# Batch 0's expert choice moved behind the last pair's division, and the last batch's result made by row tiles in four PSUM banks

## The chip, the cores and the metric

The kernel runs on one core of one Trainium2 chip. The metric is the device time of one execution in microseconds (us). The core's engines are TensorE (PE: matmuls, and transposes by matmul), VectorE (DVE), ScalarE (ACT), GpSimd (POOL) and SyncE (SP, which here issues all DMAs). Each works through its own queue in program order, and they meet only at semaphores.

## The reference, cut to what matters

A decoder block over x of 4 batches x 512 tokens x 128 channels, in float32: a 16-head causal self-attention with a pruning mask, a 4-head cross-attention, and a feed-forward in which each token takes one of 8 experts. The part around the change:

```
y = softmax(att) @ v                                   # 16 heads; the kernel multiplies by 1/sum behind "@ v"
x = x + y @ W_proj.T + b_proj
...
logits = h @ Wr.T                                      # h = layernorm(x)
expert_idx = argmax(softmax(logits))
inter = sum_e (expert_idx == e) * gelu(h @ W1[e] + b1[e])
y = inter @ Wo + bo + h
out = (y - mean(y)) * rsqrt(var(y) + eps) * gamma + beta
x = x + out
```

## The kernel before, in words

Every engine's order is written out by hand in one function per engine; P = 128, NT = 4 row tiles of 128 tokens, C = 128 channels. Three stages follow each other.

**Attention.** 64 heads (4 batches x 16) are taken as 32 pairs `p` (L1069 on PE, L1472 on DVE, L721 on ACT, L513 on POOL). For a pair, PE turns the probabilities (`transpose_probs`, `transpose_rest`, L870), ACT copies them out of PSUM (`probT`, L662), DVE takes the reciprocals of the row sums (`invert`, L1284), POOL spreads them over columns (`inv_cols`, L415), PE turns those (`spread_inverse`, L900), ACT copies them (`inv_wide`, L668), PE multiplies with the values (`values`, L849), DVE multiplies by the reciprocals (`scale_values`, L1290), and PE projects (`project_out`, L859). In each pair, the scores of the next are already made between these steps; the last pair, p = 31, has no next one (`ahead` is false), and so little other work. Behind it ACT copies the projection out (L676), PE turns it (L921) and DVE adds it to x (L1295).

**Side work of batch 0.** In the last batch's eight pairs (p = 24 to 31, `n` = 0, 2, ... 14) batch 0's cross-attention and expert choice are slipped in: a step on PE ahead of the values (`side_step(p, n)`, all in bank 4), a step on DVE (`side_middle(n)`) and one at the pair's end (`side_end(n)`). At n = 12 `side_end` runs `route_pick` (L1388 to L1400: seven small operations on a 128x32 tile, each waiting for the one before, and three that write `pick3`), which ends the choice of the expert. In the next pair, n = 14 and p = 31, PE turns `pick3` into masks (`mask`, L1034), and DVE copies these to `maskT16` (L1458).

**Feed-forward.** Batch after batch: the masks are spread to all rows (L1103), 8 experts x 4 column groups x 3 matmuls follow (L1128 to L1130) with a mask product on DVE for each expert (L1406, L1407), then four Gelus on ACT (L752). `down()` (L1136) is the last product: for each of four column groups `i` it waits for that group's Gelu and does four matmuls, one for each row tile, into the four parts of bank 7; only the sixteenth tells DVE. Batches 0 to 2 have theirs beside the next batch's experts. For the last batch all that follows is alone: `down_out` (L1419) adds the residual on 128x512, `result_moments` (L1187, L1190) takes mean and variance of four row tiles, POOL raises the variances to -0.5 (`power`, L366 and L367), `result` subtracts and scales (L1524, four times), multiplies by the root and adds x (L1532, four times), and SP writes the batch with one DMA of 256 KB (L348). `own(...)` on DVE makes the engine wait for its own instruction.

Of the kernel before, what the change touches and what calls it, by code (L numbers as in the profile page):

```python
# [55 lines left out]
def program(nc, a, out):  # L56
    with ExitStack() as ctx:  # L57
# [3 lines left out]
        def sem(name):  # L61
            return ctx.enter_context(nc.semaphore(name))
# [206 lines left out]
        res_ready = sem("res_ready")  # L269
        res_free = sem("res_free")  # L270
        pick_own = [sem(f"pick_own{t}") for t in range(NT)]

# [35 lines left out]

        LAST = HEADS - H
        BACKWARD = tuple(reversed(range(NT)))  # L310

# [23 lines left out]
        def _(sp):  # L335
# [8 lines left out]
            sp.sem_inc(res_free, 1)  # L344
            with sp.Fori(0, B) as b:
                sp.wait_ge(res_ready, 1)
                sp.sem_inc(res_ready, -1)
                sp.dma_start(out[bass.ds(b, 1), :, :].rearrange("o (t p) c -> p (o t) c", p=P),  # L348
                             res[:, :, :]).then_inc(stored, 16)
                sp.wait_ge(stored, 16)  # L350
                sp.sem_inc(stored, -16)
                sp.sem_inc(res_free, 1)

        @block.gpsimd
        def _(pool):
# [210 lines left out]
            power(RESULT, FFN_EPS)  # L566
            power(RESULT, FFN_EPS)

# [201 lines left out]
        def _(pe):  # L770
# [298 lines left out]
            for p in range(PAIRS_ALL):  # L1069
# [13 lines left out]
                if n == 0 and b:  # L1083
                    attention_rows(b - 1)
                if 2 * p >= LAST:
                    pe.wait_ge(tr_read, 5 * p + 4)
                    side_step(p, n)
                values(p)
                if part_of(2 * p + 1) < PARTS:
                    pe.wait_ge(ib_read, p + 1)  # L1090
                    project(part_of(2 * p + 1))
# [80 lines left out]
            experts({}, None)  # L1172
            down()

        @block.vector
        def _(dve):
# [284 lines left out]
            def side_end(n):  # L1461
# [5 lines left out]
                if n == 8:  # L1467
                    route_norm(0)
                if n == 12:
                    route_pick()  # L1470

            for p in range(PAIRS_ALL):  # L1472
# [3 lines left out]
                if pruning:  # L1476
                    pick_best()
                invert(p)
                if ahead:
                    biased(p + 1, ORDER[0:2])  # L1480
# [9 lines left out]
                if 2 * p >= LAST:  # L1490
                    side_middle(n)
                if 2 * p == LAST - 2:
# [6 lines left out]
                if n == ROUNDS - 1 and b + 1 < B:  # L1499
                    prune_wait((1, 0))  # L1500
                    mark_dropped((1, 0), marked)
                scale_values(p)
                if ahead:
                    biased(p + 1, ORDER[4:8])
# [71 lines left out]
            start_result()  # L1576
            down_out()
            result_moments()
            result(row_of(B - 1))

# [37 lines left out]
```

## Time and profile before

| | before |
|---|---|
| median of 3 runs | 605.57 us (604.7 to 608.4) |
| the profiled execution | 604.56 us, its span 602.9 us |
| PE busy | 555.1 us (92% of the span), 3320 instructions |
| DVE busy | 451.0 us (75%), 1628 instructions |
| ACT busy | 356.0 us (59%) |
| POOL busy | 250.9 us (42%) |
| DMA | 7.58 MB, 3.8% of the 16 engines' time |

The span runs from the first to the last instruction; 1.7 us of the time lie around it. PE is the busiest engine. The last attention pair ends at about 457 us of the span, and the feed-forward fills the rest. A PE matmul of 32-bit data is two instructions in the records. "Busy" overlaps: the ends of matmuls are modelled, and a row of several instructions shows the time from its first start to its last end.

### The profile page before, as it was taken

The page shows a single profiled execution, that of the slowest core. Times are in us where ns is not written, and L with a number is a line of the kernel's source. Part 1 is how long each engine was busy: PE and PEld are TensorE (multiplying, and loading weights), DVE is VectorE, ACT ScalarE, POOL GpSimd, SP SyncE. Part 2 cuts the span into 40 slices and gives each one's busy share as a digit, 9 for nine tenths or more (in the row PEclk, how much of TensorE's full clock was granted, in tenths as well). Part 3 has the DMA queues.
Part 4 walks back from the last instruction along what each step waited for, and adds up shares of the span by engine and source line. Part 5 has one row for each costly group of instructions (what it writes and reads, how often), then busy time and mean ns, then how long its engine had stood idle before and what let it go on. Part 6 is the DMA issues. An engine that isn't in the chain of part 4 may idle for free. (4 is left out here: it accounts for less than half of the span.)

```text
span 602.9 us, 11008 instructions
## 1 busy us (share of the span) xinstructions
PE 555.1 (92%) x3320; PEld 371.2 (62%) x3320; DVE 451.0 (75%) x1628; ACT 356.0 (59%) x916; POOL 250.9 (42%) x365
## 2 busy tenths in 40 slices
PE   2899769999999999999999999998878999999994
PEld 0555545566666666666666666665555777877673
DVE  3799989999679999679999756555635748577542
ACT  1465468878878878878888877877660031311201
POOL 2447556663563443563443466557641211202000
PEclk9899979999999999999999999999988999999998
DMA  8200000000000000000000000000000000000000
GB/s 287 102 1 2 1 1 2 1 2 1 2 1 2 2 1 2 1 2 1 1 2 1 2 1 2 1 2 1 1 2 0 1 2 18 1 1 17 2 17 18
DMA packets 4426, 7.58 MB, mean 13 GB/s; under 512 B 601, under 2 KB 3193, under 8 KB 4114
## 3 DMA queue, kind: packets, MB, share of 16 engines
q1 hardware_dynamic: 4370, 6.90, 3.4%
q8 instruction: 27, 0.44, 0.3%
q14 instruction: 29, 0.24, 0.1%
HBM read 5.85 MB, written 1.05 MB: 11 GB/s over the span
## 5 line engine op out<-in xcount | busy, mean ns | idle before, releaser
L657 ACT ACTIVATE prob<-neg,low 128x384 f32<-128x384 f32 (+3 forms) x256 | 140.8, 555 | 20.2 <-DVE low L1277 20.2
L1235 DVE MATCH_REPLACE8 work<-best,work 128x131 f32<-128x131 f32 (+1 forms) x208 | 97.6, 481 | 0.0
L870 PE MATMUL bank<-ident,prob 128*128 128x128 f32 x640 | 87.3, 276 | 9.3 <-DVE low L1277 5.6
L1227 DVE MAX8 best<-work 128x8 f32<-128x131 f32 (+1 forms) x208 | 89.0, 485 | 4.9 <-POOL work L407 4.6
L870 PEld LDWEIGHTS bank<-ident,prob 128*128 128x128 f32 x640 | 74.9, 142 | 23.7 <-DVE low L1277 6.1
L662 ACT COPY probT<-bank 128x512 f32<-128x512 f32 x160 | 87.0, 586 | 1.4 <-PE bank L870 1.4
L390 POOL TENSOR_TENSOR qkl<-qk,qkh 128x512 fp32r<-128x512 f32 x64 | 82.1, 1284 | 11.6 <-POOLq L360 10.5
L421 POOL CAST qkh<-qk 128x512 fp32r<-128x512 f32 x64 | 39.2, 613 | 113.7 <-ACT qk L617 113.7
L849 PE MATMUL bank<-probT,VP 128*64 128x128 f32 (+3 forms) x512 | 76.6, 442 | 0.0
L1277 DVE CUSTOM_DVE_ANT_0 neg<-bank,room 128x512 f32<-128x512 f32 (+3 forms) x128 | 55.9, 484 | 24.7 <-PE bank L837 24.7
L1277 DVE CUSTOM_DVE_ANT_0 neg<-bank,bias 128x512 f32<-128x512 f32 (+3 forms) x128 | 55.6, 482 | 12.0 <-PE bank L837 9.8
L837 PE MATMUL bank<-qkh 64*128 64x512 f32 (+3 forms) x256 | 51.5, 399 | 6.0 <-DVE low L1277 3.4
L849 PEld LDWEIGHTS bank<-probT,VP 128*64 128x64 f32 x512 | 31.9, 137 | 35.6 <-issue 34.2
L657 ACT ACTIVATION_READ_ACCUMULATOR prob<-neg,low 128x1 f32 x256 | 48.9, 191 | 0.0
L366 POOL TENSOR_SCALAR rstd<-mv 128x4 f32<-128x4 f32 x16 | 3.8, 235 | 108.1 <-POOLq L365 108.1
L415 POOL COPY inv_cols<-inv 128x512 f32<-128x512 f32 x32 | 19.5, 610 | 59.2 <-DVE inv L1284 51.1
L837 PEld LDWEIGHTS bank<-qkh 64*128 64x128 f32 x256 | 24.1, 185 | 29.6 <-issue 17.8
L837 PE MATMUL bank<-qkl,qkh 64*128 64x512 f32 (+3 forms) x256 | 41.5, 320 | 0.0
L837 PE MATMUL bank<-qkh,qkl 64*128 64x512 f32 (+3 forms) x256 | 41.4, 319 | 0.0
L859 PE MATMUL bank<-room,w_proj 128*128 128x512 f32 x64 | 36.0, 645 | 2.2 <-DVE room L1290 2.2
L617 ACT ACTIVATE qk<-bank,bq_neg 128x512 f32<-128x512 f32 x32 | 22.0, 687 | 26.2 <-PE bank L813 26.1
L668 ACT COPY inv_wide<-bank 128x512 f32<-128x512 f32 x32 | 18.8, 586 | 27.4 <-PE bank L900 27.4
(204 smaller groups left out, 1112.4 us busy)
## 6 DMA issues: line engine op xcount, KB each, us to landing
w<-in_w SPq DMA_DIRECT2D x1, 2048.0 KB
x<-in_x SPq DMA_DIRECT2D x4, 256.0 KB, 6.0
w_in<-in_w_in SPq DMA_DIRECT2D x1, 1024.0 KB, 5.7
out<-bias SPq DMA_DIRECT2D x4, 256.0 KB, 2.3
w_proj<-in_w_proj SPq DMA_DIRECT2D x1, 512.0 KB
w_in<-in_w_v SPq DMA_DIRECT2D x1, 512.0 KB
w<-in_w SPq DMA_DIRECT2D x1, 256.0 KB
xwq<-in_xwq SPq DMA_DIRECT2D x1, 64.0 KB
```

Of the source, the lines that this page charges most:

```text
L390: return nc.gpsimd.tensor_tensor(low_, full, high.bitcast(F32), ALU.subtract)
L421: own(nc.gpsimd.tensor_copy(qkh[i][:, part, :], qk[:, part, :]))
L617: activation(qk[:, part, :], bank[7][:, :], ACT.Identity, scale=scale, bias=bias_).then_inc(qk_read, 1)
L657: activation(tile(prob[h], t), tile(neg[h], t), ACT.Exp, scale=-1.0, bias=low[h][:, t:t + 1], accum_out=total[:, t, h:h + 1]).then_inc(exp ...
L662: copy(probT[:, m, :], bank[4 if m % 2 else 3][:, :]).then_inc(tr_read, 1)
L837: ins = mm(score_tile(p, h, t), q_[i][s, 0, tok(t)], k_[i][s, 1, 0:W[t]], start=(n == 0), stop=(n == 2))
L849: last = mm(bank[5][h * HD:(h + 1) * HD, k * P:T], VP[half % 2][:, k, c], probT_cols(k, h), start=(k == 0), stop=(k == 2))
L859: ins = mm(bank[6][:, :], w_proj[:, pair, :], y, start=(pair == 0), stop=(pair == PAIRS - 1))
L870: ins = nc.tensor.transpose(to[:, first + (t - k) * P:first + (t - k + 1) * P], prob[h][:, QOFF[t] + k * P:QOFF[t] + (k + 1) * P], ident[: ...
L1227: v.max(best[:, t, :], row).then_inc(pick_own[t], 1)
L1235: v.match_replace(row, best[:, t, :], row, MARK).then_inc(pick_own[t], 1)
L1277: v.tensor_tensor_reduce(out=tile(neg[h], t), in0=score_tile(p, h, t), in1=tile(bias[b % 2], t), scale=1.0, scalar=3.0e38, op0=ALU.add, op ...
```

## The change

Two places are edited.

**The last pair (p = 31).** DVE's `route_pick` goes from the end of pair 30 to behind `invert(31)`. PE's mask transposes go from ahead of `values(31)` to behind them, and DVE's copy of the masks goes behind `scale_values(31)`. No instruction is added or removed.

**The last batch's result.** PE's sixteen last matmuls are put in another order: it waits for all four Gelus, then takes row tile after row tile, each with its four column groups, into a bank of its own (7, 6, 0, 1), and tells DVE after each. DVE runs add, statistics, mean and variance, and the subtraction for each row tile alone, each step waiting for the one before; behind the fourth tile come the four last products, each with its own signal to SP. POOL's power runs once for each tile on 128x1 in place of once on 128x4. SP's loop stops one batch earlier, and the last batch goes out in four DMAs of 64 KB.

```diff
--- before
+++ after
@@ -268,6 +268,11 @@
         res_ready = sem("res_ready")
         res_free = sem("res_free")
+        last_mm = sem("last_mm")
+        last_var = sem("last_var")
+        last_rstd = sem("last_rstd")
+        last_own = sem("last_own")
+        last_ready = sem("last_ready")
         pick_own = [sem(f"pick_own{t}") for t in range(NT)]
 
@@ -307,6 +312,7 @@
 
         LAST = HEADS - H
+        LAST_BANKS = (7, 6, 0, 1)
         BACKWARD = tuple(reversed(range(NT)))
 
@@ -342,7 +348,7 @@
                 sp.dma_start(dst, src).then_inc(load_rest, 16)
             sp.sem_inc(res_free, 1)
-            with sp.Fori(0, B) as b:
+            with sp.Fori(0, B - 1) as b:
                 sp.wait_ge(res_ready, 1)
                 sp.sem_inc(res_ready, -1)
@@ -350,6 +356,10 @@
                 sp.sem_inc(stored, -16)
                 sp.sem_inc(res_free, 1)
+            for t in range(NT):
+                sp.wait_ge(last_ready, t + 1)
+                sp.dma_start(out[B - 1, tok(t), :], res[:, t, :]).then_inc(stored, 16)
+            sp.wait_ge(stored, 16 * NT)
 
         @block.gpsimd
@@ -564,7 +574,11 @@
                 attend_side(b, False)
             power(RESULT, FFN_EPS)
-            power(RESULT, FFN_EPS)
+            for t in range(NT):
+                pool.wait_ge(last_var, t + 1)
+                own(nc.gpsimd.tensor_scalar(rstd[:, RESULT, t:t + 1], mv[:, RESULT, t, 1:2], FFN_EPS, None, ALU.add))
+                nc.gpsimd.tensor_tensor(rstd[:, RESULT, t:t + 1], rstd[:, RESULT, t:t + 1], halfpow[:, t:t + 1],
+                                        ALU.pow).then_inc(last_rstd, 1)
 
         @block.scalar
@@ -1082,10 +1096,12 @@
                 if n == 0 and b:
                     attention_rows(b - 1)
-                if 2 * p >= LAST:
+                if 2 * p >= LAST and ahead:
                     pe.wait_ge(tr_read, 5 * p + 4)
                     side_step(p, n)
                 values(p)
+                if not ahead:
+                    side_step(p, n)
                 if part_of(2 * p + 1) < PARTS:
                     pe.wait_ge(ib_read, p + 1)
@@ -1170,7 +1186,12 @@
             experts_start()
             experts({}, None)
-            down()
+            pe.wait_ge(gelu_done, NF)
+            for t in range(NT):
+                for i in range(NF):
+                    last = mm(bank[LAST_BANKS[t]][:, 0:C], interT[:, i, tok(t)], w2[:, i, :], start=(i == 0),
+                              stop=(i == NF - 1))
+                last.then_inc(last_mm, 1)
 
         @block.vector
@@ -1466,8 +1487,6 @@
                 if n == 8:
                     route_norm(0)
-                if n == 12:
-                    route_pick()
 
             for p in range(PAIRS_ALL):
@@ -1476,6 +1495,8 @@
                     pick_best()
                 invert(p)
+                if not ahead:
+                    route_pick()
                 if ahead:
                     biased(p + 1, ORDER[0:2])
@@ -1488,7 +1509,8 @@
                     attention_add(b - 1)
                 if 2 * p >= LAST:
-                    side_middle(n)
+                    if ahead:
+                        side_middle(n)
                 if 2 * p == LAST - 2:
                     moments(row_of(1), 1)
@@ -1500,6 +1522,8 @@
                     mark_dropped((1, 0), marked)
                 scale_values(p)
+                if not ahead:
+                    side_middle(n)
                 if ahead:
                     biased(p + 1, ORDER[4:8])
@@ -1574,9 +1598,25 @@
             expert_inputs(4, E)
             start_result()
-            down_out()
-            result_moments()
-            result(row_of(B - 1))
+
+            def last_step(ins, n):
+
+                ins.then_inc(last_own, 1)
+                dve.wait_ge(last_own, n)
+
+            dve.wait_ge(beta_added, 1)
+            for t in range(NT):
+                dve.wait_ge(last_mm, t + 1)
+                last_step(v.tensor_tensor(res[:, t, :], bank[LAST_BANKS[t]][:, 0:C], res[:, t, :], ALU.add), 3 * t + 1)
+                last_step(v.bn_stats(stats[:, RESULT * NT + t, :], res[:, t, :]), 3 * t + 2)
+                v.bn_aggr(mv[:, RESULT, t, :], stats[:, RESULT * NT + t, :]).then_inc(last_var, 1)
+                dve.wait_ge(last_var, t + 1)
+                last_step(v.scalar_tensor_tensor(out=res[:, t, :], in0=res[:, t, :], scalar=mv[:, RESULT, t, 0:1],
+                                                 in1=wide[:, 3, :], op0=ALU.subtract, op1=ALU.mult), 3 * t + 3)
+            for t in range(NT):
+                dve.wait_ge(last_rstd, t + 1)
+                v.scalar_tensor_tensor(out=res[:, t, :], in0=res[:, t, :], scalar=rstd[:, RESULT, t:t + 1],
+                                       in1=row_of(B - 1)(t), op0=ALU.mult, op1=ALU.add).then_inc(last_ready, 1)
```

PE in the last pair, before: the transposes of the reciprocals (L900), the last probabilities (L870), the masks (`pick`, L1034), the values (L849) and the projection (L859).

```order
L870 MATMUL bank<-ident,prob 128x128 x16
L900 MATMUL bank<-ident,inv_cols 128x128 x4
L870 MATMUL bank<-ident,prob 128x128 x4
L1034 MATMUL bank<-ident,pick 24x128 x4
L849 MATMUL bank<-probT,VP 64x512 x2
L849 MATMUL bank<-probT,VP 64x384 x2
L849 MATMUL bank<-probT,VP 64x128 x2
L849 MATMUL bank<-probT,VP 64x256 x2
L859 MATMUL bank<-room,w_proj 128x512
```

The same place now, where line numbers are 14 higher (the masks are L1048):

```order
L884 MATMUL bank<-ident,prob 128x128 x16
L914 MATMUL bank<-ident,inv_cols 128x128 x4
L884 MATMUL bank<-ident,prob 128x128 x4
L863 MATMUL bank<-probT,VP 64x512 x2
L863 MATMUL bank<-probT,VP 64x384 x2
L863 MATMUL bank<-probT,VP 64x128 x2
L863 MATMUL bank<-probT,VP 64x256 x2
L1048 MATMUL bank<-ident,pick 24x128 x4
L873 MATMUL bank<-room,w_proj 128x512
```

The four mask transposes have moved from ahead of the values to between the values and the projection.

DVE in the last pair, before: `route_pick` (L1391 to L1399), then the reciprocals of the row sums (L1284), the masks' copy (L1458) and the product with the reciprocals (L1290).

```order
L1391 TENSOR_REDUCE lsum<-lg 128x4
L1392 RECIPROCAL lsum<-lsum 128x4
...
L1397 TENSOR_REDUCE lmax<-pick 128x4
L1399 TENSOR_TENSOR pick<-pick,lmax 128x4x8 x3
L1284 RECIPROCAL inv<-total 128x8
L1458 CAST maskT<-bank 24x512
L1424 MEMSET side_mark 128x1
L1290 TENSOR_TENSOR room<-bank,inv_wide 128x512
```

And now (21 lines further down):

```order
L1305 RECIPROCAL inv<-total 128x8
L1412 TENSOR_REDUCE lsum<-lg 128x4
L1413 RECIPROCAL lsum<-lsum 128x4
...
L1418 TENSOR_REDUCE lmax<-pick 128x4
L1420 TENSOR_TENSOR pick<-pick,lmax 128x4x8 x3
L1311 TENSOR_TENSOR room<-bank,inv_wide 128x512
L1479 CAST maskT<-bank 24x512
L1445 MEMSET side_mark 128x1
```

The reciprocals of the sums are now first, and the masks' copy last.

DVE at the program's end, before:

```order
L1419 TENSOR_TENSOR bias<-bank,bias 128x512
L1187 BN_STATS stats<-bias 128x6 x4
L1190 BN_AGGR mv<-stats 128x2 x4
L1519 MEMSET mark 128x1
L1524 SCALAR_TENSOR_TENSOR bias<-bias,mv,wide 128x128 x4
L1532 SCALAR_TENSOR_TENSOR bias<-bias,rstd,x 128x128 x4
```

And now (the first four rows come four times, once for each row tile; `bias` is `res` by its buffer):

```order
L1610 TENSOR_TENSOR bias<-bank,bias 128x128
L1611 BN_STATS stats<-bias 128x6
L1612 BN_AGGR mv<-stats 128x2
L1614 SCALAR_TENSOR_TENSOR bias<-bias,mv,wide 128x128
...
L1618 SCALAR_TENSOR_TENSOR bias<-bias,rstd,x 128x128 x4
```

Where four instructions of a kind followed each other with one wait for all, sixteen single ones now stand, each behind the one whose output it reads.

## Rows read from the trace of the kernel before

**Rows 1.** Timeline, PE, last pair: start us, us, instructions [idle before <-releaser].

```profile
445.56 1.06 PE L870 MATMUL bank<-ident,prob 128*128 128x128 f32 x8 [0.92 <-ACT probT L662]
448.53 0.79 PE L900 MATMUL bank<-ident,inv_cols 128*128 128x128 f32 x4 [1.90 <-POOL inv_cols L415]
449.11 1.06 PE L870 MATMUL bank<-ident,prob 128*128 128x128 f32 x4
449.97 1.06 PE L1034 MATMUL bank<-ident,pick 128*24 128x128 f32 x4
450.96 3.03 PE L849 MATMUL bank<-probT,VP 128*64 128x512 f32 x16
454.79 0.70 PE L859 MATMUL bank<-room,w_proj 128*128 128x512 f32 x1 [0.80 <-DVE room L1290]
```

**Rows 2.** Timeline, DVE, the same stretch.

```profile
444.58 0.19 DVE L1391 TENSOR_REDUCE lsum<-lg 128x4 f32<-128x32 f32 x1 [1.26 <-DVEq L1390]
...
447.29 0.40 DVE L1399 TENSOR_TENSOR pick<-pick,lmax 128x32 f32<-128x32 f32 x3
447.60 0.20 DVE L1284 RECIPROCAL inv<-total 128x8 f32<-128x8 f32 x1
...
454.04 0.69 DVE L1290 TENSOR_TENSOR room<-bank,inv_wide 128x512 f32<-128x512 f32 x1 [2.18 <-PE bank L849]
```

**Rows 3.** Timeline, ACT and then POOL, the same stretch.

```profile
446.23 1.07 ACT L662 COPY probT<-bank 128x512 f32<-128x512 f32 x2 [0.33 <-PE bank L870]
...
447.86 0.61 POOL L415 COPY inv_cols<-inv 128x512 f32<-128x512 f32 x1 [8.12 <-POOLq L488]
```

**Rows 4.** Windows: stretch, length, PE busy (instructions), granted clock, DMA share, GB/s.

```profile
449.00:452.00 3.00, 3.00 (x14) 0.50 0.00 0
...
459.50:462.40 2.90, 2.90 (x9) 0.50 0.00 0
463.00:590.00 127.00, 126.45 (x618) 1.00 0.03 7
```

**Rows 5.** Timeline, POOL and DVE, the second batch's `route_pick`.

```profile
485.84 1.29 POOL L390 TENSOR_TENSOR qkh<-w_in,qkh 128x512 fp32r<-128x512 f32 x1 [9.15 <-POOLq L488]
485.95 1.23 DVE L1393 TENSOR_TENSOR lg<-lg,lsum 128x32 f32<-128x32 f32 x1
```

**Rows 6.** Timeline, all engines, the program's end.

```profile
588.81 2.67 ACT L752 ACTIVATE room<-bank 128x512 f32<-128x512 f32 x4 [27.77 <-ACTq L751]
...
590.60 3.73 PE L1142 MATMUL bank<-w,room 128*128 128x128 f32 x32
594.48 0.69 DVE L1419 TENSOR_TENSOR bias<-bank,bias 128x512 f32<-128x512 f32 x1 [10.21 <-DVEq L1418]
595.32 0.87 DVE L1187 BATCH_NORM_STATS2 stats<-bias 128x6 f32<-128x128 f32 x4
596.34 0.38 DVE L1190 BATCH_NORM_AGGREGATE mv<-stats 128x2 f32<-128x6 f32 x4
...
597.32 1.08 POOL L367 TENSOR_TENSOR rstd<-rstd,halfpow 128x4 f32<-128x4 f32 x1 [0.18 <-POOLq L360]
598.66 1.14 DVE L1532 SCALAR_TENSOR_TENSOR bias<-bias,rstd,x 128x128 f32<-128x128 f32 x4 [0.63 <-DVEq L1530]
600.04 0.37 SPq L348 DMA_DIRECT2D out<-bias  x1
```

**Rows 7.** Line L1532: count, duration ns min/median/max, first and last start.

```profile
L1532 DVE SCALAR_TENSOR_TENSOR bias<-bias,rstd,x x16: 344/345/353, 506.8 to 599.5; 128x128 f32<-128x128 f32 x16
```

**Rows 8.** Windows, the last DMA: stretch, length, clock, DMA share, GB/s.

```profile
600.90:602.00 1.10, 0.50 0.89 238
```

**Rows 9.** Timeline, SP at the start: two loads of 64 KB.

```profile
6.93 0.44 SPq L343 DMA_DIRECT2D xwq<-in_xwq  x1
7.42 0.45 SPq L343 DMA_DIRECT2D xwo<-in_xwo  x1
```

**Rows 10.** Timeline, DVE: the longest wait inside the first `route_pick`.

```profile
445.94 0.19 DVE L1394 TENSOR_REDUCE lmax<-lg 128x4 f32<-128x32 f32 x1 [0.50 <-DVEq L1183]
```

## The prediction

> **What bounds the kernel now.** I read four views of the profile of before: the timelines of PE, DVE, ACT and POOL around the last pair; the granted clock in windows; the timeline of the last 15 us; and the rows that price single instructions. Between the two edited places, from 463 to 590 us, PE is busy 126.45 of 127.00 us [rows 4]. So whatever the first place gives arrives 130 us later undiminished, and nothing else in between matters.
>
> *First place.* PE ends its transposes at 446.62 and stands for 1.90 us until 448.53, released by POOL's `inv_cols` [rows 1]. POOL made that from 447.86, right behind DVE's reciprocal at 447.60 [rows 2, 3]. DVE had spent 444.58 to 447.69 on the expert choice, which stands ahead of the reciprocal in its queue [rows 2]. Then PE turns the masks, 449.97 to 450.96, ahead of the values, which end at 453.99; DVE multiplies at 454.04, and the projection starts at 454.79 [rows 1, 2]. From 449 to 452 the clock is at its low level, 0.50 or 1.2 GHz, behind 1.90 us of standing and little but transposes; from 459.5 to 462.4 it is so again [rows 1, 4].
>
> *Second place.* The sixteen matmuls run from 590.60 to 594.33, then one chain has no cover: add 594.48, statistics 595.32, variance 596.34, POOL's power to 598.40, last products 598.66 to 599.80, DMA issue 600.04, end of the span 602.9 [rows 6]. From the matmuls' end that is 8.6 us.
>
> **The change part by part: the last pair.** The choice's first step, at 444.58, waits for an exponential that ACT does behind the pair's last ones, so the row sums are complete before it [rows 2]. The reciprocal then starts at about 444.4 in place of 447.60, and `inv_cols` ends 0.87 us behind its start (447.60 to 448.47 before [rows 2, 3]), at 445.3. PE is free of its transposes at 446.4 to 446.6, so the 1.90 us of standing vanish; the reciprocals' transposes start at about 446.45 instead of 448.53: **-2.1 us**. The next transposes need ACT's third copy of the probabilities, the first of the two from 446.23 [rows 3], which is over by about 446.8: no new wait. The masks leave the front of the values: 449.97 to 450.96, **-1.0 us**. They now stand between values and projection, where PE waited 0.80 us for DVE anyway [rows 1]; at the full clock they need half of 0.99, so they cost nothing there. If the clock stays up, the transposes at 449.11 (0.86 to the next start) fall to 0.43 and the values from 3.03 to about 2.3 (their first 1.4 us ran at half speed): **-1.1 us**. I take this as the likelier half, since PE would stand only 0.92 us there and reach the values, real products, at about 447.4.
>
> The price is on DVE: the expert choice now runs from 444.6 beside POOL, which after `inv_cols` goes straight into its 128x512 work (the low part of `hn`, the last expert's weights, beta): three subtractions or additions of 1.29 us each [rows 5] with casts between them. In the second batch's choice L1393, 0.19 us long when POOL rests, took 1.23 us and ended just as POOL's L390 did [rows 5]. The quiet chain is 3.1 us; masks are wanted at 449.8, so the cover is 2.1 us. One or two such holds (1.0 us each) are hidden, a third is not. I charge **+0.4 us**; the bounds are 0 and 1.5. `scale_values` and the mask transposes are what is queued behind, on DVE and PE. The masks' copy, 0.68 us, is still over before attention's last transposes need bank 4 and the add: nothing. ACT's order is untouched. POOL's last weights come about 3 us sooner. Sum of the first place: -2.1 - 1.0 - 1.1 + 0.4 = **-3.8 us**.
>
> The Trainium skill ("SBUF — State Buffer", Who interferes with whom) states that a DVE instruction with two SBUF inputs and a GpSimd instruction that reads SBUF exclude each other for a whole instruction. By it five of the choice's last steps could each be held, which speaks against this order; the row of L1393 agrees. If every one lost, the masks would come about 1.5 us late, and the first place would give -2.3 -0.4 = -2.7 us instead of -3.8.
>
> **The result by row tiles.** PE now waits for all four Gelus, which end at 591.48 [rows 6]: it starts at about 591.57, 0.97 us later than now, standing for what was covered. A row tile takes a quarter of 3.73, 0.93 us, and the first is there at about 592.65; DVE starts at 592.8, 1.7 us sooner than 594.48. But its chain by tile is longer. For one tile: add 0.29 (between 0.19 for 128x32 and 0.69 for 128x512 [rows 2, 6]), statistics 0.28 (0.87 for four that overlap), variance 0.15 (0.38 for four), subtraction 0.35 (its sister L1532 [rows 7]), and four gaps of 0.15 (595.17 to 595.32 [rows 6]): **1.67 us**, more than PE's 0.93. So DVE bounds: the fourth tile starts at 597.8, its variance ends at 598.8, its subtraction at 599.3. The first product can then start at 599.45 and end at 599.8, exactly when the last one ends now. The others follow by 0.27; the fourth waits for its own root. Four columns take 1.68 us from variance (596.72) to the power's end (598.40); one column costs at most that, and at least 0.8 if the power itself (1.08) were almost free. It ends at 599.6 to 600.5, the fourth product at 600.6 to 601.1.
>
> The DMAs: the first issue is 0.24 behind its product as now, at 600.05. SP needs 0.49 from issue to issue for 64 KB [rows 9], so the fourth goes at 601.5, by then ready. From issue to the end of the span now is 2.86 us, of which about 1.0 is the transfer of 256 KB at 238 GB/s [rows 6, 8]; a quarter of the bytes saves 0.75: end at 601.5 + 2.1 = 603.6, against 602.9. That is +0.7 us. The gap of 0.15 holds a decrement of the semaphore that the new steps lack; at 0.13, sixteen gaps give 0.3 back. I take **+0.4 us**. If the gap were nothing, the end would come 2.4 us sooner: -1.7. If it were 0.50, as once within the choice [rows 10], 16 x 0.35 = 5.6 us later: +6.3.
>
> Sum: -3.8 + 0.4 = **-3.4 us** on the profiled execution's own 604.56: 601.2. The median of the runs is 605.57; that execution lay 1.0 below it, within the spread of 604.7 to 608.4. I split the difference: **601.7 us**, 0.6% faster than the median.
>
> **The rivals.**
> *The clock falls all the same.* For: transposes still come first, and the second fall at 459.5 came behind a busy PE. Then the values run 1.5 us at full speed and 1.7 at half, the masks take 0.99 against 0.80, and the projection loses 0.4: the first place gives about -2.7 us. Time 602.8. Chance 0.25.
> *The choice is late.* POOL holds it at nearly every step; price 1.1 us more than charged: 602.8. Against: half its steps read one operand, and POOL rests for 0.2 between two of its own. Chance 0.12.
> *Both falls vanish.* The second stretch was at least 2.9 us at half speed with PE busy throughout [rows 4], and cost half of that, 1.5. All that follows comes earlier: 600.2. For: the same matmuls meet it 4 us earlier. Against: the small mask products that precede it are unchanged. Chance 0.12.
> *The row tiles do what they are for.* Gaps near zero: -1.7 in place of +0.4: 599.6. Against: each step reads its forerunner's output. Chance 0.05.
> *Slower.* A DVE step that waits on its own engine's semaphore costs 0.50, as L1394 did once, in all sixteen gaps: +6.3 - 3.8 = +2.5 us, 607.6. It decides from a gap of 0.15 + (3.4 / 16) = 0.36 us. Against: the gaps at 595.17 and 596.19 are 0.15 each [rows 6]. Chance 0.04.
> The forecast itself: 0.42.
>
> **How the numbers follow.** The likeliest case is 601.7. The range takes in the clock's and the choice's rivals with 2 us of the runs' own spread above them, 604.8, and below it reaches nearly to the row tiles' best, 599.2; outside lie the slower case, a slow median, and the two good cases together. Faster by over 1% means below 599.5, about the least that a measurement of this kernel can tell from no change: it needs both falls gone or short gaps, with a little luck in the median, 0.12. Slower by over 1% means above 611.6, which no single mechanism here reaches: 0.02. Within 1%: 0.86.
>
> **What would show it.** In the last pair, DVE's reciprocal at 444.4 and PE's turning of the reciprocals right behind the sixteenth probability transpose, without its 1.90 us; the projection at about 450.6 to 451.6, not 454.79; clock 1.00 from 449 to 452. If the choice is late, PE's masks show a wait for `pick_ready`. At the end, 0.9 us of standing on PE before the first of the last matmuls, DVE at 1.6 to 1.7 us a tile, the fourth DMA issued about 1.5 us behind the first, and from the end of PE's expert matmuls (590.60, where the last product starts now) to the end of the span 12.7 us instead of 12.3. Wrong it would be if the projection moved by less than 2 us, or if that last stretch were shorter than 11.5 or longer than 13.5 us.

## The result, and the profile after

| | before | after |
|---|---|---|
| median of the compared runs | 604.7 us (21 runs, 600.24 to 608.4) | 601.87 us (21 runs, 596.75 to 602.45) |
| the profiled execution | 604.56 us, span 602.9 | 602.44 us, span 600.7 |

The ratio of the two is 0.9937 (it is not the quotient of the medians, which is 0.9953), with a 95% interval of 0.9916 to 0.9958: the change makes the kernel about 3.8 us faster (2.5 to 5.1). The changed kernel was measured a second time in a later comparison, 600.18 us (6 runs) against 606.1 us (11 runs), ratio 0.9888, interval 0.9856 to 0.9919.

The instructions are the same in kind and nearly in number. The line of busy times of the page of after:

```profile
PE 555.5 (92%) x3320; PEld 371.4 (62%) x3320; DVE 454.6 (76%) x1630; ACT 356.5 (59%) x916; POOL 254.2 (42%) x371
```

PE is as busy as it was; what has changed is where it stands and at what clock it works. The program's stages are best compared one by one, each from a fixed instruction to the next. The experts' last matmul is taken to end 0.23 us behind its start, where PE starts the next product in the kernel before (590.60); its recorded end lies 0.16 us later and overlaps that product.

| stage | before | after | predicted |
|---|---|---|---|
| start to the last pair's first probability transpose | 443.58 | 446.25 | no change |
| from there to its projection ("the pair") | 11.20 | 7.67 | -3.8 |
| projection to the experts' last matmul's end | 135.82 | 135.81 | no change |
| from there to the end of the span ("the tail") | 12.26 | 11.00 | +0.4 |

The two edited stages have given 3.53 and 1.26 us. This one execution reached the last pair 2.67 us later than that of before, with not one changed instruction ahead of it; that is the runs' own spread, to which the last section comes back.

**The last pair, after.** Timeline of PE (compare [rows 1]):

```profile
446.25 1.06 PE L884 MATMUL bank<-ident,prob 128*128 128x128 f32 x8 [0.46 <-ACT prob L671]
448.25 1.06 PE L884 MATMUL bank<-ident,prob 128*128 128x128 f32 x8 [0.93 <-ACT probT L676]
449.15 0.60 PE L914 MATMUL bank<-ident,inv_cols 128*128 128x128 f32 x4
449.58 0.62 PE L884 MATMUL bank<-ident,prob 128*128 128x128 f32 x4
450.14 2.37 PE L863 MATMUL bank<-probT,VP 128*64 128x512 f32 x16
453.41 0.60 PE L1048 MATMUL bank<-ident,pick 128*24 128x128 f32 x4 [0.90 <-PEq L1046]
453.92 1.12 PE L873 MATMUL bank<-room,w_proj 128*128 128x512 f32 x2
```

The reciprocals' transposes (L914) follow the probabilities' without the 1.90 us of standing, and the values (L863) start 3.89 us behind the pair's first transpose in place of 7.38. New is the wait of 0.90 us ahead of the masks (L1048), for the expert choice. Timeline of DVE, same stretch (compare [rows 2]):

```profile
447.02 0.20 DVE L1305 RECIPROCAL inv<-total 128x8 f32<-128x8 f32 x1 [1.04 <-ACT prob L671]
...
447.91 1.29 DVE L1414 TENSOR_TENSOR lg<-lg,lsum 128x32 f32<-128x32 f32 x1
449.35 0.19 DVE L1415 TENSOR_REDUCE lmax<-lg 128x4 f32<-128x32 f32 x1
...
450.02 1.19 DVE L1417 TENSOR_TENSOR pick<-pick,rank 128x32 f32<-128x32 f32 x1
451.36 0.19 DVE L1418 TENSOR_REDUCE lmax<-pick 128x4 f32<-128x32 f32 x1
451.69 1.57 DVE L1420 TENSOR_TENSOR pick<-pick,lmax 128x32 f32<-128x32 f32 x3
453.19 0.68 DVE L1311 TENSOR_TENSOR room<-bank,inv_wide 128x512 f32<-128x512 f32 x1
```

And of POOL (compare [rows 3, 5]):

```profile
447.29 0.61 POOL L425 COPY inv_cols<-inv 128x512 f32<-128x512 f32 x1 [4.89 <-DVE inv L1305]
447.87 1.28 POOL L400 TENSOR_TENSOR qkh<-w_in,qkh 128x512 fp32r<-128x512 f32 x1
...
449.89 1.28 POOL L400 TENSOR_TENSOR w1l<-w,w_high 128x512 fp32r<-128x512 f32 x1 [0.18 <-POOLq L370]
...
451.91 1.31 POOL L502 TENSOR_TENSOR x<-x,wide 128x512 f32<-128x512 f32 x1
```

The choice's first step, not shown, starts at 447.26. Three of DVE's rows are long, 1.29, 1.19 and 1.57 us (the last is three instructions, 0.40 us together in the kernel before), and each ends within 0.05 us of one of POOL's operations with two inputs (449.15, 451.17, 453.22). The choice takes 447.26 to 453.26, 6.0 us in place of 3.1.

Windows, PE (compare [rows 4]; length, PE busy and instructions, granted clock, DMA share, GB/s):

```profile
449.00:452.00 3.00, 3.00 (x25) 1.00 0.00 0
459.50:462.40 2.90, 2.90 (x8) 0.61 0.00 0
463.00:590.00 127.00, 126.34 (x617) 1.00 0.03 7
```

The fall within the pair is gone, the one behind the projection is there as before (458.3 to 461.8).

**The tail, after.** Timelines of PE, DVE (the first of four row tiles, and the start of the second), POOL and SP (compare [rows 6]):

```profile
590.68 3.84 PE L1192 MATMUL bank<-w,room 128*128 128x128 f32 x32 [0.77 <-ACT room L766]
...
591.95 0.29 DVE L1610 TENSOR_TENSOR bias<-bank,bias 128x128 f32<-128x128 f32 x1 [8.54 <-PE bank L1192]
592.27 0.29 DVE L1611 BATCH_NORM_STATS2 stats<-bias 128x6 f32<-128x128 f32 x1
592.61 0.18 DVE L1612 BATCH_NORM_AGGREGATE mv<-stats 128x2 f32<-128x6 f32 x1
592.82 0.35 DVE L1614 SCALAR_TENSOR_TENSOR bias<-bias,mv,wide 128x128 f32<-128x128 f32 x1
593.21 0.29 DVE L1610 TENSOR_TENSOR bias<-bank,bias 128x128 f32<-128x128 f32 x1
...
596.65 0.38 POOL L579 TENSOR_SCALAR rstd<-mv 128x1 f32<-128x1 f32 x1
597.21 0.57 POOL L580 TENSOR_TENSOR rstd<-rstd,halfpow 128x1 f32<-128x1 f32 x1 [0.18 <-POOLq L370]
...
596.98 1.18 DVE L1618 SCALAR_TENSOR_TENSOR bias<-bias,rstd,x 128x128 f32<-128x128 f32 x4
...
597.37 1.78 SPq L361 DMA_DIRECT2D out<-bias  x4
```

PE stands 0.77 us for the Gelus. A row tile takes DVE 1.26 us (591.95 to 593.21), with only 0.03 to 0.05 us from the end of a step to the start of the one that reads its output. POOL is done with the fourth root at 597.78, and the span ends at 600.74.

### The profile page after: what moved, and what is told of

The parts are those of the page before. It is cut to its first block and busy times, and to the rows that moved or that the text cites. A ratio compares the mean times of both kernels' runs of the same rounds, so it can differ in the third digit from the quotient of the medians.

```text
span 600.7 us, 11008 instructions
## 1 busy us (share of the span) xinstructions
PE 555.5 (92%) x3320; PEld 371.4 (62%) x3320; DVE 454.6 (76%) x1630; ACT 356.5 (59%) x916; POOL 254.2 (42%) x371
## 5 line engine op out<-in xcount | busy, mean ns | idle before, releaser
L400 POOL TENSOR_TENSOR qkl<-qk,qkh 128x512 fp32r<-128x512 f32 x64 | 82.3, 1286 | 11.6 <-POOLq L370 10.5
L863 PE MATMUL bank<-probT,VP 128*64 128x128 f32 (+3 forms) x512 | 76.0, 439 | 0.0
L863 PEld LDWEIGHTS bank<-probT,VP 128*64 128x64 f32 x512 | 31.7, 136 | 34.9 <-issue 33.5
```

The source lines that it names most:

```text
L400: return nc.gpsimd.tensor_tensor(low_, full, high.bitcast(F32), ALU.subtract)
L863: last = mm(bank[5][h * HD:(h + 1) * HD, k * P:T], VP[half % 2][:, k, c], probT_cols(k, h), start=(k == 0), stop=(k == 2))
```

## The experiments

Eleven runs follow: ten variants, and the changed kernel again. `pair_only`, `tail_only`, `best` and `after_again` were executed 4 to 10 times each, the others once; those are compared by the stages of their traces and not by their whole times. "Reaches" below is the time at which a run comes to the last pair's first transpose; stages are those of the table above.

**1. Each place alone.** `pair_only` is the kernel before with the edit of the last pair; `tail_only` is the changed kernel with that edit undone.

PE's part of `pair_only`, against before; DVE's two moves go with it as in the change:

```diff
-                if 2 * p >= LAST:
+                if 2 * p >= LAST and ahead:
                     ...
                 values(p)
+                if not ahead:
+                    side_step(p, n)
```

> The kernel before with the last pair's edit alone. Theory (the two places add up, nothing between them takes or gives): from the pair's first probability transposes to its projection 7.7 us as with the whole change (11.2 before), the stretch from the expert matmuls' end to the span's end 12.3 us as before; time 3.5 us under the kernel before. Rival (a gain in the pair is given back in the feed-forward): the stretch from the projection to the expert matmuls' end grows beyond 135.8 us by as much as the pair gave.

> The kernel before with the last batch's result by row tiles alone. Theory: from the expert matmuls' end to the span's end 11.0 us (12.3 before), the last pair 11.2 us as before; time 1.3 us under the kernel before. Rival (the prediction's own sum: DVE takes 1.67 us a tile): 12.7 us, time 0.4 above the kernel before.

Measured: `pair_only` 601.2 us against 606.7, ratio 0.991 (0.9882 to 0.9937), pair 7.65 us, tail 12.27. `tail_only` 603.33 us, ratio 0.9955 (0.9924 to 0.9986), pair 11.21, tail 10.99. So by the stages each place gives the same alone as together with the other: 3.55 and 1.27 us. They are independent, as they should be with 127 us of busy PE between them: from the projection to the experts' end `pair_only` needs 135.77 us, so its gain is not given back there. The whole times can't show this. The interval of `pair_only` alone, 3.8 to 7.2 us, lies above what its stage gave, and the two ratios together say 8.2 us where the full change gave 3.8; its four executions lie within 0.43 us of each other, those of the kernel before within 6.2, and how the two kernels' starts fell is in that ratio too.

**2. Each half of the pair's edit.** `masks_only` moves only the mask work behind the values; `invert_only` moves only the choice behind the reciprocal.

`invert_only`, against before:

```diff
-                if n == 12:
-                    route_pick()
...
                 invert(p)
+                if not ahead:
+                    route_pick()
```

> The kernel before with only the masks moved behind the values; the expert choice stays ahead of the reciprocals. Theory (each step of the sum by itself): PE stands its 1.9 us and the clock falls as before, only the masks' 1.0 us leave the front: first transposes to projection 10.2 to 10.4 us. Rival (the masks filled a wait that another thing then fills): 11.2 us, no change.

> The kernel before with only the expert choice moved behind the reciprocals; the masks stay ahead of the values. Theory (the choice is held by POOL and ends 6.0 us behind its start, at some 7.0 us behind the first transposes): PE stands at the masks with the values behind them, so the projection comes about 7.0 + 0.6 + 2.4 + 0.8 = 10.8 us or more behind the first transposes, most of the gain gone. Rival (holds on DVE are small, choice 3.1 us): masks ready at 4.1, projection at 3.9 + 0.5 + 2.4 + 0.8 = 7.6 to 8.0 us.

Measured: both pairs take 10.78 us, 0.42 less than before; together the halves give 3.53. Timeline of PE in `invert_only`:

```profile
446.80 0.62 PE L870 MATMUL bank<-ident,prob 128*128 128x128 f32 x4
450.57 0.60 PE L1034 MATMUL bank<-ident,pick 128*24 128x128 f32 x4 [3.14 <-PEq L1032]
451.09 2.37 PE L849 MATMUL bank<-probT,VP 128*64 128x512 f32 x16
```

The wait of 1.90 us has become one of 3.14 a few instructions later: PE comes to the masks early, the choice behind them is late, and the values, which need neither, are queued behind. And of `masks_only`:

```profile
450.33 0.83 PE L900 MATMUL bank<-ident,inv_cols 128*128 128x128 f32 x4 [1.90 <-POOL inv_cols L415]
...
451.94 3.42 PE L849 MATMUL bank<-probT,VP 128*64 128x512 f32 x16
```

The stand of 1.90 us is untouched, the clock falls from 450.6 to 454.1 as it did before, and the values, now first in line, take that fall: 3.42 us in place of 3.03. The two moves only work as one: the first makes the choice late, the second takes the masks out of the way of what the choice would hold up.

**3. The price of POOL.** `pool_waits` holds POOL back from its 128x512 work until the choice is done.

```diff
                 if g == LAST + 14:
+                    pool.wait_ge(choice_done, 1)
                     split_hn()
...
                 if not ahead:
                     route_pick()
+                    v.memset(side_mark[:, 1:2], 0.0).then_inc(choice_done, 1)
```

> The changed kernel, with POOL's work behind the last pair's inv_cols (low part of hn, last expert's weights, beta) held back until DVE's expert choice is done. Theory (POOL's operations hold the choice three times): the choice takes 3.1 instead of 6.0 us, PE no longer waits 0.90 us for the masks, first transposes to projection 7.0 instead of 7.7 us, and POOL's work is still over before it is wanted. Rival (DVE's long steps have another cause): the choice stays at 6 us. Second rival (POOL's work is now late): the projection comes at 7.0 us, but the first expert matmul no sooner than in the changed kernel.

Timelines of DVE (the three steps that were long) and then PE, `pool_waits`:

```profile
444.81 0.19 DVE L1416 TENSOR_TENSOR lg<-lg,lsum 128x32 f32<-128x32 f32 x1
...
445.99 0.19 DVE L1419 TENSOR_TENSOR pick<-pick,rank 128x32 f32<-128x32 f32 x1
...
446.66 0.40 DVE L1422 TENSOR_TENSOR pick<-pick,lmax 128x32 f32<-128x32 f32 x3
...
449.34 0.61 PE L1050 MATMUL bank<-ident,pick 128*24 128x128 f32 x4
450.20 1.13 PE L875 MATMUL bank<-room,w_proj 128*128 128x512 f32 x2 [0.26 <-DVE room L1313]
```

All three are short again, the masks follow the values without a wait, and the pair takes 7.04 us. So POOL's work beside the choice costs 0.63 us. Nothing is given back for holding it: from the projection to the experts' end this trace takes 134.27 us, no more than `after_again` below, which holds nothing and has no fall of the clock there either. The Trainium skill ("SBUF — State Buffer", Who interferes with whom) states that a DVE instruction with two SBUF inputs and a GpSimd instruction that reads SBUF shut each other out. The rows agree: the steps with one input (L1415, L1418) stay at 0.19 us beside POOL's operations, and of those with two inputs the ones that start inside one of POOL's are held to its end.

**4. The gap between dependent steps.** `own_steps` is the changed kernel with DVE waiting for its own step in the old way: it waits for 1 and counts the semaphore down again, in place of waiting for a count that goes on rising. Three of a tile's four steps go through it.

```diff
             def last_step(ins, n):
-                ins.then_inc(last_own, 1)
-                dve.wait_ge(last_own, n)
+                own(ins)
```

> The changed kernel, but three of the four steps of each row tile of the last result wait as the kernel before does: on a semaphore that is counted down again behind each wait. Theory (the count-down is what made a gap 0.15 us where the changed kernel shows 0.03 to 0.05): twelve gaps grow by 0.11, a tile takes 1.6 instead of 1.26 us, and the stretch from the expert matmuls' end to the span's end grows from 11.0 to about 12.3 us. Rival (the gaps are short because single, short instructions leave the engine sooner): 11.0 us, no change.

Timeline of DVE, `own_steps`, a tile and the next one's start:

```profile
591.23 0.29 DVE L1609 TENSOR_TENSOR bias<-bank,bias 128x128 f32<-128x128 f32 x1 [8.54 <-PE bank L1192]
591.67 0.29 DVE L1610 BATCH_NORM_STATS2 stats<-bias 128x6 f32<-128x128 f32 x1 [0.15 <-DVEq L1204]
592.12 0.18 DVE L1611 BATCH_NORM_AGGREGATE mv<-stats 128x2 f32<-128x6 f32 x1 [0.15 <-DVEq L1204]
592.34 0.35 DVE L1613 SCALAR_TENSOR_TENSOR bias<-bias,mv,wide 128x128 f32<-128x128 f32 x1
592.83 0.29 DVE L1609 TENSOR_TENSOR bias<-bank,bias 128x128 f32<-128x128 f32 x1
```

The gaps are 0.15 us where the semaphore is counted down and 0.04 where it isn't (592.30 to 592.34). A tile takes 1.60 us, and the tail 12.36: the kernel before needs 12.26. With the old way of waiting the row tiles give nothing.

**5. One Gelu at a time.** `gelu_by_group` lets the first tile's matmuls wait for one column group each.

```diff
-            pe.wait_ge(gelu_done, NF)
             for t in range(NT):
                 for i in range(NF):
+                    if t == 0:
+                        pe.wait_ge(gelu_done, i + 1)
```

> The changed kernel, but the first row tile's four matmuls wait for their own Gelu each, not for all four. Theory (DVE's chain of four tiles is the bound, and it starts 0.85 us behind what it could): the first add starts at about 1.4 us behind the expert matmuls' end instead of 2.2, and the stretch from there to the span's end is 10.2 instead of 11.0 us. Rival (PE's tiles then bound the chain): 10.6 us or more.

Timelines of PE and DVE, `gelu_by_group`:

```profile
586.86 4.10 PE L1193 MATMUL bank<-w,room 128*128 128x128 f32 x32
...
588.40 0.29 DVE L1611 TENSOR_TENSOR bias<-bank,bias 128x128 f32<-128x128 f32 x1 [7.87 <-PE bank L1193]
```

PE no longer stands, the first add comes 1.54 us behind the experts' end in place of 2.21, and the tail takes 10.32 us. This part of the change's cost, 0.67 us, could be avoided.

**6. One DMA or four.** `one_dma` sends the last batch as 256 KB behind the fourth product.

```diff
-            for t in range(NT):
-                sp.wait_ge(last_ready, t + 1)
-                sp.dma_start(out[B - 1, tok(t), :], res[:, t, :]).then_inc(stored, 16)
-            sp.wait_ge(stored, 16 * NT)
+            sp.wait_ge(last_ready, NT)
+            sp.dma_start(out[B - 1:B, :, :].rearrange("o (t p) c -> p (o t) c", p=P), res[:, :, :]).then_inc(stored, 16)
+            sp.wait_ge(stored, 16)
```

> The changed kernel with one DMA of 256 KB for the last batch in place of four of 64 KB, issued when the fourth product is done. If the transfer's size counts as before (2.86 us from the issue to the end of the span, issue 0.24 us behind the last product), with the fourth product ending at 11.30 us less what the four issues now take: the last product ends about 8.45 us behind the experts' last matmul in the changed kernel's timeline of the end, hence 8.45 + 0.24 + 2.86 = 11.5 us for the stretch, 0.5 us more than the changed kernel's 11.0. Rival: the spacing of four issues costs as much as the smaller last transfer saves, and the stretch stays at 11.0 us.

Timelines of DVE and SP, `one_dma` (its span ends at 598.76):

```profile
594.86 1.18 DVE L1617 SCALAR_TENSOR_TENSOR bias<-bias,rstd,x 128x128 f32<-128x128 f32 x4
...
596.07 0.38 SPq L360 DMA_DIRECT2D out<-bias  x1
```

The tail takes 11.14 us, 0.14 more than with four DMAs: between the two expectations, nearer to the rival. The issue comes 0.03 us behind the fourth product, where it came 0.24 behind it before (there SP issued it in a loop that first counted its semaphore down); from the issue to the end it is 2.69 us. Splitting the output brings hardly anything: the last issue to the end is 0.7 us shorter with four DMAs (2.0), but they are issued at 0.45 us from each other, so the fourth goes 0.55 us behind its product in place of 0.03.

**7. The clock behind the projection.** `filled` is the changed kernel with three matmuls whose result nobody reads, behind the last projection, where PE stands 0.77 us.

```diff
                 project_out(p)
+                if not ahead:
+                    for _ in range(3):
+                        mm(bank[3][:, :], wvh[:, 0:P], xh[1][:, :], start=True, stop=True)
```

> The changed kernel with three matmuls of 128x128 on 128x512, whose result nobody reads, behind the last pair's projection, where PE stands 0.77 us for ACT. Theory (the second fall of the clock follows a stretch in which PE stands or does small products): the clock stays at 1.00 after the projection, and from the projection to the end of the expert matmuls 134.3 instead of 135.8 us pass. Rival (the fall comes all the same, or the fillers delay attention's last transposes): 135.8 us or more.

Windows, PE, `filled`:

```profile
453.00:461.00 8.00, 7.92 (x37) 1.00 0.00 0
563.00:566.40 3.40, 3.40 (x9) 0.50 0.02 5
```

The fall behind the projection is gone, but another is there at 563, and the stage takes 135.82 us, what it took. The expectation held in its place and not in its sum. Nor is it shown that the idle matmuls did anything: `one_dma`, which has none, also lacks the fall behind the projection and has one at 562.5, and the next experiment tells the same.

**8. All of it, and the changed kernel again.** `best` has the edits of 3, 5 and 7 together; `after_again` is the changed kernel unaltered.

> Three edits on the changed kernel together: POOL's wait for the choice's end, the first row tile's matmuls waiting for one Gelu each, and the three idle matmuls behind the last projection. If they add: the last pair takes 7.0 us (changed kernel 7.67), the stretch behind the experts' last matmul 10.3 us (11.0), so 1.3 us under the changed kernel, about 5 us under the kernel before. The three idle matmuls take away the fall of the clock behind the last projection; if no other fall comes in its place, from the projection to the experts' end takes 134.3 us in place of 135.8 and the gain on the changed kernel is 2.8 us; if one comes elsewhere, as in the run with these matmuls alone, it stays 135.8. Rival: one of the first two edits gives nothing beside the other, which the two stretches show apart: 7.7 in the pair, or 11.0 at the end.

> The changed kernel as it is, a second time, beside the version with three edits and on its chip. The last pair 7.7 us and the stretch behind the experts' last matmul 11.0 us again; ratio to the kernel before 0.992 to 0.994. From the program's start to the last pair's probability transposes anything from 443.2 to 447.0 us, if that spread is the runs' own; 446.3 again if it is the changed kernel's. A fall of the clock behind the last projection, as in its first profile, with 135.8 us from the projection to the experts' end; if that fall moves from run to run, at another place.

Measured side by side: `best` 600.31 us, ratio to before 0.990 (0.987 to 0.993); `after_again` 600.18 us, ratio 0.9888 (0.9856 to 0.9919). In the profiled executions the first two edits add up as expected: pair 7.04 against 7.66 us, tail 10.33 against 11.00. The times don't show it; 1.3 us are less than what six runs of each can tell apart. `best` is not shown to be faster than the changed kernel. And `after_again`, without idle matmuls, has no fall behind the projection (granted clock in windows, PE), nor from there to 590, where the clock reads 1.00 throughout:

```profile
459.50:462.40 2.90, 2.90 (x17) 1.00 0.00 0
```

It needs 134.32 us from projection to experts' end, `best` 134.33. So the same kernel has that fall in one execution and not in the next, and for the three idle matmuls no effect is shown.

## Why the prediction was right, and where it was not

It said 601.7 us, 599.2 to 604.8, most likely within 1%; it is 601.87 us, by the ratio 0.63% faster. The sum was made of two parts, and they missed in opposite directions: the pair was sized right, the tail was wrong in its sign.

**The pair: -3.8 predicted, -3.53 measured.** By its own terms, from the rows of PE:

| term | predicted | measured | how |
|---|---|---|---|
| the stand of PE | -2.1 | -2.05 | transposes of the reciprocals 2.90 us behind the first of the pair, not 4.95 |
| masks off the front | -1.0 | -0.99 | the row itself |
| the clock | -1.1 | -1.11 | 0.15 and 0.30 on two groups of transposes, 0.66 on the values (3.03 to 2.37) |
| the choice held by POOL | +0.4 | +0.61 | between values and projection 0.90 + 0.51 us in place of 0.80 |

The first three hold to 0.05 us. The fourth was under-sized: the text allowed one or two holds as hidden and charged part of a third; there were three, and the cost of 0.61 us lies within the stated bounds of 0 and 1.5. `pool_waits` gives 0.63 for the same term by taking POOL away. The rival "the choice is late" had the right wait (PE's masks wait for the choice) but priced it at 1.5 us in all, for a hold at nearly every step, where 0.61 was measured and three of its eight rows were long. (The -2.7 us that the text gives for a place held at every step is -4.2 + 1.5; its "-2.3 -0.4" comes to the same by other terms.)

*The clock in the pair* was called the likelier half. In all ten traces in which the reciprocal comes first (`invert_only` and nine with the full edit) no fall lies inside the pair; in all three where it doesn't (before, `masks_only`, `tail_only`) one starts 5.3 to 6.0 us behind the pair's first transpose. Standing alone isn't what it follows: `invert_only` stands 3.14 us there and keeps 1.00. That the reciprocal's move takes away this fall is shown; by which property of the work ahead of it is not. The rival of a clock that falls all the same is refuted for this place. The rival in which both falls vanish was refuted by the first trace (0.61 from 459.5 to 462.4) and came true in the second, so that it was a matter of the execution, not of the kernel.

**The tail: +0.4 predicted, -1.26 measured.** The term that failed is DVE's chain for a row tile: "four gaps of 0.15", 1.67 us a tile. The durations were right (0.29, 0.29, 0.18 and 0.35, together 1.11 against 1.07 in the text), the gaps were not: 0.03 to 0.05, together 0.15 in place of 0.60. From the first add's start to the fourth subtraction's end that makes 5.0 us in place of 6.5. The prediction saw that the 0.15 us held a decrement of the semaphore, put it at 0.02 and took 0.3 us off for it, so that 1.2 of the miss of 1.66 us come from the gaps; `own_steps` shows that the decrement is 0.11 of each. Step by step, behind the experts' end:

| | predicted | measured |
|---|---|---|
| first add starts | 2.2 | 2.21 |
| fourth subtraction ends | 8.7 | 7.21 |
| fourth product ends | 10.0 to 10.5 | 8.42 |
| fourth DMA issued | 10.9 | 9.0 |
| from there to the end | 2.1 | 2.0 |

What lies ahead of the chain came as said; the chain was too long, and what lies behind it a little: from the fourth subtraction's end to the fourth issue 1.8 us in place of 2.2, and 0.1 less from there to the end, which is the rest of the miss. In it, the first issue follows its product by 0.03 us and not by the 0.24 that was read off SP's loop. Shorter than 11.5 us was named as what would make the prediction wrong, and at 11.00 this stretch is. The small rival "the row tiles do what they are for", with gaps near zero and -1.7, is what happened, at 0.05 by its chance: too little for a gap that had been read off an instruction with another way of waiting. The slower rival, 0.50 us in every gap, is refuted; no gap of the row tiles was over 0.05. Waits of that size stood only in the choice, ahead of one step: 0.50 in `masks_only`, 0.31 in `pool_waits`.

**The sum.** Both stages together give 4.79 us in the traces, where the prediction had 3.4. The ratio of the 21 runs says 3.8, with an interval of 2.5 to 5.1 that holds both. That 601.7 met 601.87 so closely is luck in part: the sum was 0.27 us too high for the pair's gain and 1.66 too low for the tail's, 1.4 us short together, and a median moves by more than that with the starts that its runs have. The base was lucky too: 3.4 us were taken from 605.1, between the median and the profiled execution of that time, and the later 21 executions of the kernel before gave 604.7. With the tail sized rightly the forecast would have been 600.0, as near to the second comparison's 600.18 as 601.7 is to the first one's median. The two medians of the first comparison lie 2.8 us apart, which the same interval holds.

## What to carry to other kernels

When a queue makes an engine wait for something early, look at what stands behind it that doesn't need it: the choice and the masks each gave 0.42 us when moved alone and 3.53 together. The choice moved alone ran PE into 3.14 us of waiting at the masks, and the masks moved alone left the stand of 1.90 us and the fall of the clock where they were. A price taken from a row holds only for the same way of waiting; before a chain of dependent steps is split into more and smaller ones, find out what its gap is made of, since here 0.11 us a step decided between a gain and a loss. Compare traces stage by stage between fixed instructions: the whole span moved by 2.2 us where the edited stages moved by 4.79.

## What the runs showed that had not been expected

**A semaphore counted down costs DVE 0.11 us each time.** Between dependent steps DVE needs 0.15 us where it waits for 1 and counts down, and 0.03 to 0.05 where it waits for a rising count. SP points the same way: 0.24 us from the last product to the issue in the loop that counts down, 0.03 in `one_dma` and in the changed kernel. But there the loop itself went away as well, and which part of the 0.2 us is the count-down's is not shown.

**POOL's instructions on one column are not always cheaper.** The addition takes 0.38 us on 128x1 and mostly 0.23 on 128x4, the power 0.57 on 128x1 and 1.04 to 1.12 on 128x4. Four roots one by one take POOL 2.3 us of power in place of 1.08; here DVE's chain hid that.

**A fall of the clock costs 1.50 us and wanders.** From projection to experts' end it takes 134.27 to 134.33 us in the five traces without a fall there and 135.77 to 135.83 in the eight with one, be it between 455 and 463 or between 562 and 571. Each of these lasts 3.4 us at 0.50; one of 6.8 us, which begins between 79.9 and 85.1, is in all thirteen traces. Outside the pair the place changes between executions of one kernel: 458.3 in the first trace of the changed kernel, 71.4 in the second.

**The spread of the runs arises in the first 25 us, with the clock's first rise.** The kernels reach the last pair at 443.2 to 444.1 us or at 445.0 to 447.7, and one row near the start tells which, the eight matmuls of the first scores, which read `VP` (L794 to L810, the same instructions in every kernel). Timeline of PE, in `best`:

```profile
16.48 2.68 PE L810 MATMUL bank<-VP 64*128 64x128 f32 x8 [0.95 <-PEq L946]
```

And in `after_again`:

```profile
16.70 4.60 PE L808 MATMUL bank<-VP 64*128 64x128 f32 x8 [0.95 <-PEq L944]
```

In seven traces the row takes 2.39 to 2.68 us, in the other six 4.60 to 4.61, nearly twice as long. A window over it reads a granted clock of 1.00 in both kinds, but that reading says nothing in the six: a window in which the trace has no record of the clock reads 1.00. The records begin at 15.0 to 16.3 us in the seven, ahead of the row, and only at 22.9 to 24.9 in the six, behind it. The four transposes that follow tell the level that the records leave out. They are shown here in `before`, where a window from 18.90 to 22.20 us has the clock on record at 0.50, in `one_dma`, where it is on record at 1.00, and in `after`, where nothing is on record yet:

```profile
18.80 1.11 PE L778 MATMUL bank<-ident,room 128*128 128x128 f32 x4
18.97 0.66 PE L791 MATMUL bank<-ident,room 128*128 128x128 f32 x4
21.31 1.11 PE L792 MATMUL bank<-ident,room 128*128 128x128 f32 x4
```

So in `after` PE still works at the low level there, and by the length of the `VP` row in all six. In all thirteen traces PE stands 0.95 us ahead of that row; in seven the clock is up before it, in six it comes up some 7 to 10 us later. Why an execution takes the one or the other start is open. The two that come last, 446.99 and 447.71, also have a fall at 71 us. Between the two groups lie 0.9 to 4.5 us, which is up to the gain of both edits together. The first comparison's two profiled executions are one of each kind, `before` early and `after` late, which is most of the 2.67 us by which `after` came later to the last pair.
